# The order of Sync's transfers in one step of a staged attention loop

### What does this kernel compute?

```python
q = rotary(proj(Wq, bq, layernorm(x)));  k = rotary(proj(Wk, bk, ctx));  v = proj(Wv, bv, ctx)
scores = einsum('bdhn,bdhm->bhnm', q, k) / sqrt(8)
prob = softmax(scores, axis=-1)
x = x + Wm @ einsum('bhnm,bdhm->bdhn', prob, v) + bm
y = layernorm(x)
top, idx = top_k(sigmoid(gate_w @ y) + gate_b, 4)          # weights top / top.sum()
routed = sum_k weight_k * (silu(y @ w1[e_k] * (y @ w3[e_k])) @ w2[e_k])
out = x + shared_expert(y) + routed
```

### What was edited?

In a step Sync first brings the row maxima of block t-1, then the queries and keys of block t+1, then stages block t+2, and last loads the tokens of block t+4 (the weights of expert t stay at the end). Nothing else is altered.

```diff
             for t in STEPS:
+                if live(t - 1):
+                    load_max(t - 1)
                 if live(t + 1):
                     load_split(t + 1)
-                if live(t - 1):
-                    load_max(t - 1)
+                if live(t + 2):
+                    stage_split(t + 2)
                 if t + 4 >= 3 and live(t + 4):
                     load(t + 4)
-                if live(t + 2):
-                    stage_split(t + 2)
                 if live(t):
                     sp.dma_start(w13_lo[:, :, t, :].bitcast(F32), w13[:, :, t, :]).then_inc(w13_loaded, 16)
```

### Where does the old version spend its time?

The page is one execution under the profiler, slowest core; times in us unless marked ns, Lnnn a source line. Parts: engine busy times, 40 slices in busy tenths (PEclk is TensorE's granted clock), DMA queues, the critical chain, the costliest instruction groups (busy, mean ns, idle before and its releaser), DMA issues.

```text
span 665.7 us, 14162 instructions
## 1 busy us (share of the span) xinstructions
PE 542.6 (82%) x3618; PEld 392.7 (59%) x3618; DVE 475.4 (71%) x1326; ACT 343.3 (52%) x898; POOL 274.4 (41%) x299
## 2 busy tenths in 40 slices
PE   3158899999999999999998996408999999999600
PEld 2024556666566665666565663207899998998500
DVE  5056567787687787777885545896888788888577
ACT  1111366566467664666564676715666666666300
POOL 6533222465446553464423333431444444444400
PEclk9666699999799998999998998558999999999855
DMA  4135444354445544453443105263544444442097
GB/s 142 48 116 138 113 107 124 112 145 129 117 131 133 127 127 122 107 138 111 122 133 101 37 33 236 80 165 90 135 123 121 129 116 114 118 123 82 9 365 261
DMA packets 70261, 82.81 MB, mean 124 GB/s; under 512 B 19411, under 2 KB 61786, under 8 KB 70067
## 3 DMA queue, kind: packets, MB, share of 16 engines
q1 hardware_dynamic: 60067, 61.85, 33.1%
q0 software_dynamic: 7104, 17.39, 8.8%
q10 hardware_dynamic: 3024, 2.76, 1.3%
HBM read 47.67 MB, written 36.26 MB: 126 GB/s over the span
## 4 chain that ended last, share of the span: by engine, by line
PE 34%; DMA 33%; SPq 23%; DVE 4%; issue 4%; ACT 1%; POOL 1%; DVEq 0%; POOLq 0%; ACTq 0%
DMA stage<-hl 24%; PE t_ps L861 11%; SPq L327 8%; SPq L339 8%; PE m_ps L883 7%; DMA mstage<-nmt 4%; PE s_ps L850 4%; PE o_ps L873 3%; PE o_ps L696 2%; PE t_ps L684 2%; DMA out<-yo 2%; PE m_ps L752 1%; SPq L348 1%; DVE yh L1229 1%; SPq L313 1%
## 5 line engine op out<-in xcount | busy, mean ns | idle before, releaser
L934 DVE TENSOR_REDUCE nm<-s_ps 128x2 f32<-128x512 f32 x256 | 171.0, 681 | 74.5 <-PE s_ps L673 72.8
L511 ACT ACTIVATE pt<-t_ps 128x512 f32<-128x512 f32 x256 | 139.3, 599 | 66.7 <-PE t_ps L684 65.3
L673 PE MATMUL s_ps<-kbd,qs 96*128 96x512 f32 x256 | 109.2, 504 | 21.9 <-DMA kbd<-stage 16.1
L479 POOL DMA_INDIRECT ys<-ysb,meta x80 | 78.8, 985 | 111.2 <-DVE ysb L1206 109.0
L684 PE MATMUL t_ps<-qs,kbd 104*128 104x256 f32 x512 | 91.6, 298 | 12.1 <-ACT pt L511 7.0
L684 PEld LDWEIGHTS t_ps<-qs,kbd 104*128 104x128 f32 x512 | 78.6, 193 | 30.4 <-ACT pt L511 13.6
L696 PE MATMUL o_ps<-pt,vt 128*32 128x256 f32 x1024 | 83.9, 400 | 0.0
L861 PE MATMUL t_ps<-w_hi,xtt 128*128 x320 | 79.2, 329 | 0.0
L673 PEld LDWEIGHTS s_ps<-kbd,qs 96*128 96x128 f32 x256 | 47.6, 205 | 46.7 <-DMA kbd<-stage 18.1
L458 POOL DMA_INDIRECT xs<-rows,slotu x64 | 65.0, 1016 | 21.6 <-issue 17.5
L430 POOL TENSOR_SCALAR rstd<-mv 128x1 f32<-128x1 f32 x32 | 8.0, 250 | 149.7 <-DVE mv L977 94.4
(11 more groups left out here) (133 smaller groups left out, 1002.1 us busy)
## 6 DMA issues: line engine op xcount, KB each, us to landing
stage<-hl SPq DMA_DIRECT2D x96, 128.0 KB
xt<-xs SPq DMA_DIRECT2D x80, 128.0 KB
yg<-ys SPq DMA_DIRECT2D x16, 512.0 KB, 5.4
qs<-stage SPq DMA_DIRECT2D x16, 384.0 KB
kbd<-stage SPq DMA_DIRECT2D x64, 96.0 KB
w_lo<-w SPq DMA_DIRECT2D x16, 352.0 KB, 8.9
w_lo<-w SPq DMA_DIRECT2D x1, 4096.0 KB, 13.2
x_all<-x SPq DMA_DIRECT2D x16, 128.0 KB, 2.2
```

The costliest lines, as they stand in the source:

```text
L479: pool.indirect_dma_start(ys, bass.IndirectOffsetOnAxis(ap=meta[:, i % LT, 1:2].bitcast(U32), axis=0), ysb[:, i % TS, :], None, bounds_che ...
L511: act.activation(pt[:, pair % 2, 2 * hh:2 * hh + 2, :].rearrange("p j n -> p (j n)"), t_ps[hh][:, :], ACT.Exp, scale=SCALE).then_inc(exp_d ...
L673: mm = pe.matmul(s_ps[hh][:, :], qs[0:QK, b % QSLOTS, g, c * P:(c + 1) * P], kbd[0:QK, b % QSLOTS, g, 2 * hh:2 * hh + 2, :].rearrange("p j ...
L934: dve.tensor_reduce(nm[:, b % 2, at:at + HG * NC + 1:HG * NC], s_ps[hh][:, :].rearrange("p (j n) -> p j n", j=2), AX.X, ALU.max, negate=Tr ...
```

### How fast was the old version?

| what | before |
|---|---|
| time, median of 3 runs | 663.0 us (654.73 to 663.52) |
| profiled execution, its own time | 667.7 us |
| its span in the profile | 665.7 us |
| TensorE matmul busy | 542.6 us (82%) |
| VectorE busy | 475.4 us (71%) |
| ScalarE busy | 343.3 us (52%) |
| GpSimd busy | 274.4 us (41%) |
| mean granted clock of TensorE | 0.888 |
| chain that ended last | TensorE 34%, DMA 33%, Sync's queue 23% |
| of it the transfers from `hl` to `stage` | 24% |

### What did the forecast say?

A 22.3 us loop of Sync and its transfers was taken to pace attention; removing a stall of 1.35 to 1.9 us a step over 14 or so blocks gives 19 to 27 us, taken as 18: 645 us, range 630 to 663.

### Did it help?

Run time went up by 3.6%.

The changed kernel takes 683.9 us (681.67 to 688.17, 6 runs) against 660.62 us before (654.73 to 663.52, 6 runs): a ratio of 1.0365, with a 95% interval of 1.0305 to 1.0425. It is slower.

A forecast was written before the change was run, and what follows sets the result against it.

The forecast's parts named there:

- now go out during the 10 us landing: Sync's step in attention: maxima and tokens issued while staging lands, so 4.0 us leave the loop.
- 22.3 us loop through the staging's landing: Attention phase before the change: Sync and its transfers set the pace, one staging landing at 234.98 us, the next at 257.30.
- The strongest way to the other side: Sync waits for maxima before fetching keys; staging lands 2.5 us or more later; loop 23.3 us; slower by over 2%: 0.09.
- ScalarE's wait for the staging to land: Before the copy into `hl`: about 1.9 us a step, leaving TensorE's next weight load idle for 1.35 us.
- 20.4 to 20.9 us a step: TensorE's need per attention step, 22.3 less 1.35 to 1.9 us; Sync's loop falls below it, to some 19.5 us.
- the 18 us forecast: Whole-kernel gain taken, from 19 to 27 us reckoned as 1.35 to 1.9 us a step over 14 or so blocks.
- 4.0 us that both the maxima and the tokens leave free: Sync's loop: `hl` whole at 237.03 us, staging starts only at 242.60, after key loads end at 238.60.
- The 1 to 1.5 us that it gave back: Sync's loop: estimated part of the 4.0 us that returns because staging packets queue behind the key loads.
- the 2.5 us of its other way: In the slower case, staging lands 2.5 us or more later behind the key loads, giving a 23.3 us loop.
- a reserve: Gain taken as 18 us instead of 19 to 27, because a denser TensorE may be granted less clock.

### Why was the prediction wrong?

The prediction was 645 us and faster; the time is 683.9 us and slower, because the change puts each block's tokens behind the six staging transfers, and VectorE needs them before they then land. That is shown by moving parts of the change. With the tokens put back ahead of the staging and the maxima left first, the kernel took 647.62 us; with only the tokens moved, 691.93 us; with the order of the full change but the tokens fetched one step earlier, 646.57 us; the kernel before took 661.51 us beside them.

*The step that failed* is the prediction's sentence that the row maxima and the tokens "now go out during the 10 us landing" of the staging, so that their time simply leaves the loop of Sync and its transfers. It treats the tokens as a transfer that nobody waits for. The trace of before had what was needed to check that. In its timeline from 218 to 260 us they are issued just ahead of a staging and used soon after:

```profile
219.71 0.37 SPq L313 DMA_DIRECT2D x_all<-x  x1
...
220.69 5.21 SPq L327 DMA_DIRECT2D stage<-hl  x6
...
224.08 0.42 DVE L916 BATCH_NORM_STATS2 st<-x_all 128x6 f32<-128x256 f32 x1
```

Issue at 219.71 plus a landing of 2.2 us is 221.9, and the layernorm takes them at 224.08: about 2.2 us to spare (1.9 to 4.9 us in the other steps). The move costs the six issues, 5.2 us here, and then the landing itself, which goes from 2.2 to 7.8 us behind the staging packets, as the pages of before and after have it (the last figure, the median in us):

```profile
x_all<-x SPq DMA_DIRECT2D x16, 128.0 KB, 2.2
```

```profile
x_all<-x SPq DMA_DIRECT2D x16, 128.0 KB, 7.8
```

That makes an estimate of 5.2 + 5.6 = 10.8 us against 2.2 us of slack, without the wait for a whole `hl` ahead of the staging, behind which the tokens now stand too (42.8 us over the run). The Trainium skill ("DMA: Bandwidth & Descriptors", section "Queues, rings and completion order") says that Sync's transfers share one ring on each DMA engine and that a ring's descriptors are consumed in order; the traces agree, with landings of 2.2 and 2.8 us where the tokens go ahead of the staging and 7.8 to 8.0 us in the three kernels where they go behind it.

VectorE itself stands for only some 2 us a step in the middle of attention, but the lateness closes a loop: VectorE works in program order, so the maxima queue behind the layernorm, TensorE behind the maxima, the next `hl` behind TensorE, the next staging behind `hl`, and the next tokens behind that staging. The Trainium skill ("Perfetto Trace Analysis", section "Tensor Engine Instruction (MATMUL, LD_WEIGHTS)") calls VectorE's queue a strict FIFO; the trace agrees, as the reduction of a bank that TensorE's record ends at 222.85 us starts at 223.79, behind statistics that waited 2.24 us for the tokens.

One lap of this loop is 22.5 us in the changed kernel, no shorter than the 22.3 us loop through the staging's landing that the change had opened, so nothing is won in the middle of attention. The loss came while the pipeline fills: from the key loads at 48.38 and at 47.74 us, four steps took 75.8 us before and 89.1 us after. There VectorE stands 5.1 to 5.4 us for the tokens of each of the first three blocks that come late, and TensorE stands for the maxima behind them. Its matmuls' wait from 65 to 130 us (total us, times, longest), before and after:

```profile
PE s_ps L673 <- DVE nm L934: 0.4, 1, 0.4
```

```profile
PE s_ps L673 <- DVE nm L934: 14.5, 5, 5.9
```

*The strongest way to the other side* that the prediction named was that Sync, with the maxima first, waits for them before it can fetch the next keys: 677 us. It came near in time by luck, as it named the wrong mover. Sync does wait 110.6 us for the maxima in the changed kernel, and part of that is a symptom, since the low part of the maxima also stands behind the late layernorm in VectorE's program. But with the maxima first and the tokens ahead of the staging, Sync stands 122.1 us for the maxima and their landing in `mstage`, and the kernel is 13.9 us faster than before.

*The rest* of the prediction fits the kernels in which the tokens are in time. It held that ScalarE's wait for the staging to land, ahead of its copy into `hl`, sets the pace, and that without this wait TensorE sets the period. ScalarE waited there in 13 blocks before, in 4 with the maxima alone moved and in 2 with the tokens a step early, and in both fast kernels 70% of the chain that ended last is TensorE's. Forecast were 20.4 to 20.9 us a step: with the maxima alone moved the key loads come every 20.7 us between 206 and 310 us (103.5 us in 5 steps), with the tokens a step early every 19.9 us. The gain of 13.9 and 14.9 us is near the 18 us forecast. But the prediction counted on 4.0 us that both the maxima and the tokens leave free, and the tokens' share bought nothing: staging ahead of the tokens (646.57 us) gains no more than the maxima alone give (647.62 us), as TensorE is the limit by then. The 1 to 1.5 us that it gave back for staging packets behind the key loads, and the 2.5 us of its other way, are measured by no run here.

### What carries over to other kernels?

Before a transfer is moved behind others on a queue, read two times from the trace: when it lands, and when its first reader takes it. The move costs the issue time of what now goes ahead and also a longer landing behind its packets, and where the sum is over the slack, follow the reader's engine in its program order to see whether the delay comes back to the queue as a loop. A load without a slot to wait for can be fetched a step earlier, which with the same order took the kernel from 683.9 to 646.6 us; and a long wait on the issuing engine is no proof that the transfer it stands at is to blame.

### What did the runs show of the hardware that was not expected?

Where the tokens come late, TensorE's clock is also lower while the pipeline fills. From 65 to 125 us its granted clock, a mean of the levels of 1.2 and 2.4 GHz, is 0.80 with the full change and 0.77 with the tokens alone moved, against 0.88 before and 0.88 and 0.89 in the two fast kernels (the maxima alone moved, and the tokens fetched a step early). The windows of the full change, and then of the kernel with the maxima alone (stretch, length, busy us of each engine with its count, granted clock, DMA share, GB/s):

```profile
65.00:125.00 60.00, 47.36 (x273) 30.56 (x273) 34.71 (x70) 23.75 (x49) 17.62 (x19) 0.80 0.33 100
...
213.00:302.00 89.00, 82.68 (x615) 55.27 (x607) 67.13 (x207) 53.48 (x118) 45.54 (x52) 1.00 0.42 127
```

```profile
65.00:125.00 60.00, 56.55 (x381) 38.21 (x381) 41.78 (x92) 34.94 (x73) 20.62 (x23) 0.88 0.43 123
...
213.00:302.00 89.00, 87.56 (x656) 59.58 (x655) 69.55 (x213) 57.71 (x127) 50.87 (x58) 1.00 0.50 136
```

From 65 to 125 us TensorE's records number 273 instead of 381, it is busy 47 us instead of 57, and its clock is the lower one; the slower kernel is also at an earlier step of the fill there. How much of the loss in the fill is the clock and how much the waiting itself was not taken apart, and over the whole run the mean clock is 0.888 before and after. The prediction kept a reserve, 18 us of gain where it reckoned 19 to 27, in case a denser TensorE is granted less clock. No run here shows that: from 213 to 302 us TensorE is busy 85.6 us at a clock of 0.96 before, and 87.6 us at 1.00 with the maxima alone moved.
